# Second attention layer: the probabilities are scaled on ScalarE instead of VectorE, and the reciprocal moves ahead of the next row maximum

## The diff under test

In the second layer VectorE's scaling of the probabilities by the reciprocal row sum is dropped, and ScalarE does it, in place, as an activation Copy with the reciprocal as its scale, ahead of the next tile's exponential. On VectorE the reciprocal of the tile before now stands ahead of the row maximum, where it stood behind it. The first layer had this order already and is unchanged.

```diff
 # ScalarE
-            def normalise(n, s):
-
-                act.wait_ge(A[0]["rowinv"], made(n))
-                act.activation(probs0[:, s % 2, :], probs0[:, s % 2, :], ACT.Copy, scale=rowinv[:, s % 4:s % 4 + 1])\
-                   .then_inc(A[0]["probs"], 1)
+            def normalise(layer, n, s):
+
+                probs = (probs0, probs1)[layer]
+                act.wait_ge(A[layer]["rowinv"], made(n))
+                act.activation(probs[:, s % 2, :], probs[:, s % 2, :], ACT.Copy, scale=rowinv[:, s % 4:s % 4 + 1])\
+                   .then_inc(A[layer]["probs"], 1)
...
-                    if layer == 0 and ((current and s >= 1) or (prev and s < 1)):
-                        normalise(n - 1, s - 1)
+                    if (current and s >= 1) or (prev and s < 1):
+                        normalise(layer, n - 1, s - 1)
                     if current:
                         exponentials(layer, n, s)
 # VectorE
             def normalise(layer, n, s):
...
                 dve.wait_ge(S["exp"], made(n, 2))
                 dve.reciprocal(rowinv[:, col], rowsum[:, col]).then_inc(S["rowinv"], 1)
-                if layer == 0:
-                    return
-                dve.wait_ge(S["rowinv"], made(n))
-                dve.tensor_scalar(probs[:, s % 2, :], probs[:, s % 2, :], rowinv[:, col], None, ALU.mult)\
-                   .then_inc(S["probs"], 1)
...
-                    if layer == 0 and ((current and s >= 1) or (prev and s < 1)):
+                    if (current and s >= 1) or (prev and s < 1):
                         normalise(layer, n - 1, s - 1)
                     if current:
                         row_shift(layer, n, s)
...
-                    if layer == 1 and ((current and s >= 1) or (prev and s < 1)):
-                        normalise(layer, n - 1, s - 1)
                     if (current and s >= 2) or (prev and s < 2):
                         probs_lo(layer, n - 2, s)
```

More of the change, by code:

```diff
@@ L1309, in normalise @@
                 S = A[layer]
-                probs = probs1
                 col = slice(s % 4, s % 4 + 1)
```

## The computation

```python
hidden = jnp.concatenate([context, latents], axis=1)          # 512 + 256 = 768 keys
q = latents @ Wq.T ; k = hidden @ Wk.T ; v = hidden @ Wv.T    # split in heads of 96
scores = jnp.einsum('bkgqd,bksd->bkgqs', q, k) * scale
attn = jax.nn.softmax(scores.astype(jnp.float32), axis=-1)
out = jnp.einsum('bkgqs,bksd->bkgqd', attn, v)                # heads joined
return out @ Wo.T
```

## The kernel as it stood

| | |
|---|---|
| time, median of 3 runs | 1272.34 us (1272.02 to 1273.78) |
| profiled execution, its own time | 1274.0 us |
| its span in the trace | 1272.2 us |
| TensorE matmuls busy | 1138.8 us (90%) |
| VectorE busy | 761.3 us (60%) |
| ScalarE busy | 654.3 us (51%) |
| row maximum of the second layer (L1297), 64 times | 60.6 us, 947 ns each |
| its exponential (L1032), 64 times | 57.8 us, 903 ns each |
| its scaling on VectorE (L1318), 64 times | 42.3 us, 661 ns each |

### Its profile

How to read it: one execution, slowest core, us unless ns; L and a number is a source line. 1 busy time by engine, 2 the same in 40 slices (tenths; PEclk the granted TensorE clock), 3 DMA queues, 4 the chain that set the end, 5 groups by cost and what they waited for, 6 DMA issues and landing times.

```text
span 1272.2 us, 18852 instructions
## 1 busy us (share of the span) xinstructions
PE 1138.8 (90%) x6196; PEld 948.4 (75%) x6196; DVE 761.3 (60%) x1596; ACT 654.3 (51%) x1669; POOL 365.0 (29%) x266
## 2 busy tenths in 40 slices
PE   3689999999999999987789867899999999577997
PEld 2578888888888888865567656788888888456886
DVE  4356665666656665554677853657566666657563
ACT  3477777777777878763321212555444544533000
POOL 4165656556474646210000220110111200103000
PEclk9789999999999999998879969999999999788999
DMA  5021221212121202111310000120100000212000
GB/s 186 4 83 50 66 68 50 82 49 80 44 74 50 82 33 74 34 65 38 113 45 1 13 25 1 26 92 14 32 20 25 30 8 1 79 50 66 1 1 33
DMA packets 27815, 60.08 MB, mean 47 GB/s; under 512 B 3922, under 2 KB 6995, under 8 KB 27764
## 3 DMA queue, kind: packets, MB, share of 16 engines
q1 hardware_dynamic: 27060, 58.88, 14.9%
q10 hardware_dynamic: 704, 0.53, 0.1%
HBM read 51.01 MB, written 8.39 MB: 47 GB/s over the span
## 4 chain that ended last, share of the span: by engine, by line
PE 65%; DVE 12%; ACT 10%; issue 9%; POOL 2%; DMA 2%; DVEq 0%; ACTq 0%; SPq 0%; POOLq 0%
PE psum L216 19%; PE psum L218 18%; PE psum L217 18%; DVE pairs L221 6%; PE psum L708 5%; ACT pairs L1050 3%; ACT plain L1032 2%; ACT plain L1075 1%; PE psum L777 1%; PE psum L895 1%; POOL pairs L671 1%; DVE plain L449 1%; DVE plain L447 1%; ACT pairs L1080 1%; PE psum L849 1%
## 5 line engine op out<-in xcount | busy, mean ns | idle before, releaser
L216 PE MATMUL psum<-pairs 128*128 128x512 f32 (+7 forms) x1584 | 597.4, 377 | 20.0 <-DVE pairs L221 11.5
L218 PE MATMUL psum<-pairs 128*128 128x512 f32 (+7 forms) x1584 | 569.7, 360 | 0.0
L217 PE MATMUL psum<-pairs 128*128 128x512 f32 (+7 forms) x1584 | 569.5, 360 | 0.0
L221 DVE TENSOR_TENSOR pairs<-psum,pairs 128x512 fp32r<-128x512 f32 (+4 forms) x480 | 280.8, 613 | 350.4 <-ACT pairs L1050 266.7
L216 PEld LDWEIGHTS psum<-pairs 128*128 128x128 f32 (+2 forms) x1584 | 297.7, 188 | 74.5 <-DVE pairs L221 18.3
L218 PEld LDWEIGHTS psum<-pairs 128*128 128x128 f32 (+2 forms) x1584 | 296.3, 187 | 47.8
L217 PEld LDWEIGHTS psum<-pairs 128*128 128x128 f32 (+2 forms) x1584 | 298.1, 188 | 38.0
L321 POOL TENSOR_TENSOR pairs<-plain,pairs 128x512 fp32r<-128x512 f32 (+2 forms) x120 | 161.6, 1352 | 407.5 <-ACT pairs L315 407.5
L345 POOL TENSOR_TENSOR small<-small 128x4 f32<-128x4 f32 (+1 forms) x61 | 56.0, 919 | 421.9 <-DVE small L1510 253.7
L1050 ACT ACTIVATE pairs<-psum 128x512 fp32r<-128x512 f32 (+1 forms) x256 | 129.9, 534 | 74.9 <-PE psum L218 71.9
L708 PE MATMUL psum<-ident,plain 128*128 128x128 f32 x896 | 134.6, 278 | 28.5 <-DVE pairs L221 20.6
(11 more groups left out here) (102 smaller groups left out, 889.1 us busy)
## 6 DMA issues: line engine op xcount, KB each, us to landing
plain<-w SPq DMA_DIRECT2D x80, 256.0 KB, 2.6
w_scratch<-plain SPq DMA_DIRECT2D x14, 512.0 KB, 2.6
plain<-w_scratch SPq DMA_DIRECT2D x14, 512.0 KB, 3.3
plain<-w_w SPq DMA_DIRECT2D x14, 512.0 KB, 4.6
plain<-w_qkv SPq DMA_DIRECT2D x24, 192.0 KB, 2.4
plain<-ffn_w SPq DMA_DIRECT2D x14, 256.0 KB, 3.1
plain<-w_o SPq DMA_DIRECT2D x16, 192.0 KB, 2.6
plain<-ctxT SPq DMA_DIRECT2D x4, 512.0 KB, 6.7
```

What stands on the lines that cost most here:

```text
L216: pe.matmul(o, a[0], b[0], start=first, stop=False)
L217: pe.matmul(o, a[0], b[1], start=False, stop=False)
L218: return pe.matmul(o, a[1], b[0], start=False, stop=last)
L221: return dve.tensor_tensor(pr[1], src, pr[0].bitcast(F32), ALU.subtract)
```

## On the chip

Run time went up by 0.61%.

The kernel after takes 1280.53 us (median of 10 runs, 1274.31 to 1285.96), beside 1272.18 us for the kernel before in the same set: a ratio of 1.0061, with a 95% interval of 1.0035 to 1.0088. Run again beside the kernel before on two other occasions, the same kernel gave 1.0052 (1.0039 to 1.0066) and 1.0037 (1.0019 to 1.0055). It is slower by about half a per cent, 4 to 8 us.

A forecast was written before the change was run, and what follows sets the result against it. TensorE was taken to bound most of the second attention layer, a chain through VectorE and ScalarE its last half head. 1.4 to 2.2 us plus about 0.3 us made about +2 us: 1274.3 us, between 1271.3 and 1277.5.

The forecast's parts named there:

- Where TensorE bounds the steps: Second attention layer, 900 to 940 us: TensorE busy 39.75 of 40 us, so moving work is worth nothing.
- The removal of VectorE's scaling: Second half of last head: the 0.62 us scaling runs beside the exponential, off the chain; dropping it gives nothing.
- The reciprocal, moved ahead of the row maximum: Last head's second half: adds 0.18 to 0.28 us to each of eight chained steps, 1.4 to 2.2 us in all.
- The scaling of the last tile: End of the last head: with nothing left to hide it, about 0.3 us longer on ScalarE (0.90 for 0.62).
- The sum of about 2 us: Whole kernel: chained steps plus last tile's scaling, about +2 us or 0.16%, within the 0.2% bound, leaning to slower.
- The named way to a clear loss: Low parts 0.2 to 0.3 us later in all 64 steps; some 20 TensorE-bound steps lose 4 us more, 1278 us.

## Looking back

### Why the prediction was wrong

The main cause of the loss: in the drain behind the last head ScalarE now has to scale the last tile before it may write the high part of the tile ahead of it. That makes the drain 1.34 us longer (4.78 us from the last reciprocal to the first row statistics of the feed-forward, against 3.44): 0.82 us by the order alone (with the change in the last head and the drain only, the clock held and the drain took 4.26 us), the rest because TensorE's clock falls earlier in it. The feed-forward behind, whose code is unchanged, then runs 4.8 us longer (137.6 us against 132.8), with a granted clock of 0.88 and 0.97 in stretches that before had at 0.99 and 1.00. Together that is 6.1 us; the whole change lost 4.4 to 8.4 us in three measurements. The kernel before with only that one order copied into its drain lost 0.30% (0.15% to 0.46%), beside 0.52% for the whole change on the same chip, with the same 137.6 us. The whole change with only that order put back was at 1.0017 of the kernel before, beside 1.0037 for the whole, and at 0.9997 on another chip, with 131.8 and 131.7 us behind the drain. So the drain is more than half of the loss by the medians; the intervals are too wide to say how much more.

Step by step:

- **Where TensorE bounds the steps, nothing was to be gained or lost. Right.** TensorE is busy 39.75 of 40 us in both traces, and with the change in the first three heads alone the kernel took 1273.14 us beside 1274.12.
- **The removal of VectorE's scaling was to give nothing back. Right.** VectorE's next low part waits for ScalarE 1.44 us in a step where it waited 0.72.
- **The reciprocal, moved ahead of the row maximum, was to lengthen each of eight steps at the layer's end, where the engines wait for one another in a chain, by 0.18 to 0.28 us, 1.4 to 2.2 us in all. Right in kind, too large in size.** The row maximum does not use the reciprocal's result and starts 0.07 us behind it; the 0.18 us were read from an operation that had to wait for that result. The step that the prediction read grew from 5.55 to 5.66 us. From the row maximum at 1076.43 us to the one eight steps later the kernel before takes 49.87 us, and the kernel with the change in the last head and the drain alone 50.04, with the clock's low stretches equally long in both: 0.17 us in all. With the reciprocal moved and the scaling left on VectorE the kernel took 1272.87 us beside 1274.12.
- **The scaling of the last tile was to cost 0.3 us, the difference of two durations (0.90 and 0.62). This step failed.** It took the drain, the steps behind the last tile, as a single chain through the scaling. But ScalarE serves two tiles there, in program order: with the scaling put ahead, the high part of tile 14 waits for the reciprocal of tile 15, the last (1.43 us idle), and for its scaling (0.93 us). Measured: 0.82 us while the clock held (a drain of 4.26 us with the change in the last head and the drain alone), and 1.34 us in the trace of after, where the last transposes already ran at the lower clock (1.51 us for 0.92), instead of 0.3.
- **The sum of about 2 us ended at the layer's last instruction. This failed too, and by more.** No term was there for what a longer pause does to TensorE's clock: 4.8 us behind the drain. The profile had shown the danger: the clock already stood at 0.66 from 1100 to 1120 us before the change.
- **The named way to a clear loss, low parts coming too late in steps bound by TensorE, is not what happened.** With the change in the first three heads alone the ratio was 0.9976 (0.9954 to 0.9997). The time that this way gave, 1278 us, came near by luck, for another reason; it lay outside the range itself, which ended at 1277.5, below the 1280.5 that was measured.

On the clock: of TensorE's two levels (1.2 and 2.4 GHz) the lower holds, in the trace of after, from about 1138 to 1148 us, 1162 to 1169, 1179 to 1189 and 1220 to 1223; in that of before, in the same part of the program, from about 1134 to 1141, 1154 to 1161 and 1171 to 1175. Ahead of the first fall TensorE had only two short bursts of transposes in the drain, with pauses of 1.42 and 2.35 us (before: 1.35 and 1.53). The low stretches added in the feed-forward are about 7 us in the one near 1180 and 3 us in the one at 1220. The granted clock is 0.50 from 1182 to 1189 us. At half the clock TensorE gets through half as much, so by estimate the added stretches cost about 5 us, close to the measured 4.8. The Trainium skill ("TensorE: Matmul & The Clock Gate", Part 1) states that the throttled state is the default and that activity releases it. The traces agree as far as they go: in that of before the clock falls at about 1133.8 us, behind the pauses of the drain, and is back at about 1140.6 us, with TensorE at work again since 1136.20.

What stays open: the rest of the loss, some 0.2%. Part of it is seen in the layer itself, which from its first exponential to its last reciprocal took 344.90 us before, and 345.95 and 346.01 us in two traces of the whole change, with a longer first stretch at the lower clock in the second half of the last head (about 10.2 us instead of 3.4). That longer stretch stands in all five traces in which ScalarE scales in every head, and in one of the five others, that of the kernel before with only the drain made late, whose code ahead of the drain is unchanged. Whether the change makes it more frequent was not tested.

A late drain does not bring the clock down behind it in every execution. The change in the last head and drain alone was at 1.0014 with an interval of 0.9988 to 1.0039, and its trace had a drain of 4.26 us without the slower feed-forward behind it; there the low stretch ahead of the drain was the shorter one. The four traces with the slower feed-forward had both the late drain and the longer stretch, and the two with the longer stretch and the drain's order put back did not slow down. So in these traces it took both; why, no run shows.

### What to carry to other kernels

When work moves to another engine, follow that engine's program order through the pipeline's drain, where two stages of different tiles meet: an operation put ahead for the steady state may stand in front of one that the end is waiting for. A microsecond added to a pause of TensorE can cost several (here 4.8 us behind a drain that was 1.34 us longer): look at the granted clock behind it, in code that the change does not touch. And compare kernels by many executions with their mean clocks, since a single pair of traces showed 2.9 us of difference ahead of anything that had changed.

### What the runs showed of the hardware that was not expected

- The time of one and the same kernel goes with its mean granted clock, almost on a line: the kernel before took 1269.02 us at 0.959, 1274.83 at 0.951 and 1284.17 at 0.942, about 9 us for each 0.01. The kernel after lies within 2 us of the same line (1274.31 us at 0.952, 1285.96 at 0.942; the kernel before at 0.952: 1274.0). So most of the loss shows as a lower clock, 0.946 to 0.949 against 0.953 to 0.954.
- The clock's pattern in the feed-forward repeats: four traces of two different kernels with a drain over 4.6 us show 0.88 with 181 matmuls and 0.97 with 243 in the same two stretches. A fifth late drain, of 4.26 us, shows 1.00 in both, so the drain alone does not set the pattern.
- Two VectorE operations that do not depend on each other start 0.03 to 0.07 us apart (reciprocal of 0.10 or 0.15 us, row maximum); one that needs the other's result starts 0.18 us behind it (reciprocal, scaling).
